# A fused eight-core transformer block: one product for depth net and gate, bias tables padded to 128 partitions, and a new order of steps

**Profile.** One profiled execution on the slowest core, in us unless ns is written; L12 is line 12 of the kernel. 1 busy time (PEld: TensorE's weight loads), 2 busy tenths in 40 slices (PEclk: granted clock), 3 DMA queues, 4 the chain that ended last, 5 costly groups with the idle time before them and its releaser, 6 DMA issues.

```text
span 171.3 us, 2688 instructions; the slowest of 8 cores (168.7 to 171.3 us)
## 1 busy us (share of the span) xinstructions
PE 158.5 (93%) x912; PEld 124.9 (73%) x912; DVE 106.0 (62%) x320; ACT 65.6 (38%) x207; POOL 10.4 (6%) x23
## 2 busy tenths in 40 slices
PE   6787999999999978899999998989978999999992
PEld 6565799799987765467875875458747779989990
DVE  4165646792624662888769995855358523839764
ACT  2015128844033744795058003236136404612220
POOL 5020110000100010100110002000001001000000
PEclk9999999999999999999999999999999999999999
DMA  5999999998009897000000001011100000000001
GB/s 121 230 276 324 210 341 320 319 348 308 37 0 279 221 271 212 0 0 4 2 0 0 0 0 61 13 29 63 28 10 2 4 0 0 0 4 0 0 0 61
DMA packets 5988, 17.55 MB, mean 102 GB/s; under 512 B 692, under 2 KB 2776, under 8 KB 5592
## 3 DMA queue, kind: packets, MB, share of 16 engines
q1 hardware_dynamic: 5256, 16.61, 32.7%
q10 hardware_dynamic: 720, 0.79, 1.8%
HBM read 16.61 MB, written 0.78 MB: 102 GB/s over the span
## 4 chain that ended last, share of the span: by engine, by line
PE 72%; DMA 13%; DVE 5%; ACT 4%; issue 2%; ACTq 1%; SPq 1%; DVEq 0%
PE psum L508 66%; DMA rel_rows<-room_late_tile 5%; DMA x_loaded<-in_x_in 4%; DMA room_late_tile<-rel_rows 4%; PE psum L677 3%; PE psum L533 2%; DVE residual_rows_tile L1443 2%; ACT room_late_tile L1041 1%; ACT room_probs_tile L971 1%; SPq L460 1%; PE psum L778 1%; DVE bn_stats_tile L1101 1%; PE psum L797 1%; DVE room_probs_tile L1157 1%; ACTq L1067 0%
## 5 line engine op out<-in xcount | busy, mean ns | idle before, releaser
L508 PE MATMUL psum<-normed_columns_tile,w_slot 128*128 128x128 f32 x256 | 31.2, 277 | 0.0
L508 PEld LDWEIGHTS psum<-normed_columns_tile,w_slot 128*128 128x128 f32 x256 | 30.0, 192 | 0.9 <-issue 0.7
L508 PE MATMUL psum<-w_slot,hidden_columns_tile 128*128 128x256 f32 x128 | 30.1, 382 | 0.5 <-DVE residual_rows_tile L1443 0.5
L949 ACT ACTIVATE hidden_columns_tile<-psum,packed_weights 128x128 f32<-128x128 f32 x64 | 18.3, 369 | 28.4 <-PE psum L508 28.4
L508 PEld LDWEIGHTS psum<-w_slot,hidden_columns_tile 128*128 128x128 f32 x128 | 23.4, 190 | 4.5 <-issue 1.8
L1443 DVE SCALAR_TENSOR_TENSOR residual_rows_tile<-psum,gates_tile,residual_rows_tile 128x256 f32<-128x256 f32 x30 | 14.0, 482 | 3.8 <-PE psum L508 3.1
L508 PE MATMUL psum<-spline_weights,room_late_tile 128*128 128x256 f32 x64 | 14.6, 382 | 0.1
L487 POOL TENSOR_TENSOR rstd_tile<-rstd_tile,minus_half 128x1 f32<-128x1 f32 (+1 forms) x12 | 7.0, 584 | 118.7 <-DVE rstd_tile L1108 118.7
L508 PEld LDWEIGHTS psum<-spline_weights,room_late_tile 128*128 128x128 f32 x64 | 11.8, 190 | 2.0 <-issue 0.5
L508 PE MATMUL psum<-packed_weights,normed_columns_tile 128*128 128x512 f32 (+3 forms) x40 | 10.7, 393 | 1.2 <-ACT normed_columns_tile L891 1.2
L1266 DVE SCALAR_TENSOR_TENSOR x_tile<-psum,gates_tile,x_tile 128x256 f32<-128x256 f32 x8 | 3.9, 483 | 11.8 <-PE psum L508 11.8
(11 more groups left out here) (180 smaller groups left out, 231.7 us busy)
## 6 DMA issues: line engine op xcount, KB each, us to landing
w_slot<-in_units SPq DMA_DIRECT2D x16, 512.0 KB, 8.7
packed_weights<-in_packed SPq DMA_DIRECT2D x1, 2711.5 KB, 28.6
spline_weights<-in_spline_w SPq DMA_DIRECT2D x2, 1024.0 KB, 21.6
packed_weights<-in_packed SPq DMA_DIRECT2D x3, 256.0 KB, 6.6
packed_weights<-in_packed SPq DMA_DIRECT2D x1, 512.0 KB, 11.0
rel_rows<-room_late_tile SPq DMA_DIRECT2D x2, 255.0 KB, 4.6
ctx_columns<-in_ctx_t ACTq DMA_DIRECT2D x2, 128.0 KB, 4.3
packed_weights<-in_packed SPq DMA_DIRECT2D x2, 128.0 KB, 3.9
```

The source lines that it names most:

```text
L508: return pe.matmul(o, a, b, start=start, stop=stop)
L949: last = nc.scalar.activation(HID[t][n % 2][:, h, :], hidden(t, n)[:, h, :], ACT.Relu, bias=bias[:, h:h + 1])
```

**Old kernel.**

- device time, median of 3 runs: 175.25 us
- lowest and highest run: 172.3 and 175.33 us
- span of the profiled execution, slowest core: 171.3 us
- spans of the 8 cores: 168.7 to 171.3 us
- TensorE busy: 158.5 us, 93%
- VectorE busy: 106.0 us, 62%
- ScalarE busy: 65.6 us, 38%
- GpSimd busy: 10.4 us, 6%
- chain of waits on TensorE: 72%
- chain of waits on DMA: 13%
- mean granted TensorE clock, by core: 0.996 to 1.000

**Reference program.**

```python
def _L0_ffn_ref(x, gate_w, gate_b, dp_w1, dp_b1, dp_w2, dp_b2, ew1, eb1, ew2, eb2):
    h = jax.nn.relu(xf @ dp_w1 + dp_b1)                      # depth net, 256 -> 128
    entropy = jax.nn.softplus(h @ dp_w2 + dp_b2)[:, 0]       # 128 -> 1
    norm = jnp.clip((entropy - TH_LO) / (TH_HI - TH_LO), 0.0, 1.0)
    k_tok = jnp.clip(jnp.round(MIN_E + norm * (E - MIN_E)).astype(jnp.int32), MIN_E, E)
    logits = xf @ gate_w + gate_b                            # gate, 256 -> 4
    top_logits, top_idx = jax.lax.top_k(logits, E)
    # softmax over the first k_tok of them -> dense_w
    hid = jax.nn.relu(jnp.einsum('td,edh->teh', xf, ew1) + eb1[None, :, :])
    y = jnp.einsum('teh,ehd->ted', hid, ew2) + eb2[None, :, :]
    out = jnp.einsum('te,ted->td', dense_w, y)

def _moa(x, ...):                                            # layer d
    gates = _topk_gates(x @ gate_w, KA)                      # 8 heads, 2 for each token
    q = (jnp.einsum('bsd,edh->bseh', x, q_w) + q_b) * HD ** (-0.5)
    scores = jnp.einsum('bqeh,bkh->beqk', q, k) + rel        # rel: q times a table of 129 offsets
    p = jax.nn.softmax(scores, axis=-1)
    out = jnp.einsum('bqeh,ehd,bqe->bqd', ctx, o_w, gates)
    return out + jnp.einsum('bqe,ed->bqd', gates, o_b)

def _moe_ffn(x, gate_w, w1, b1, w2, b2):                     # layer f, 16 experts
    gates = _topk_gates(x @ gate_w, KF)
    h = jax.nn.relu(jnp.einsum('bsd,edh->bseh', x, w1) + b1)
    out = jnp.einsum('bseh,ehd,bse->bsd', h, w2, gates)
    return out + jnp.einsum('bse,ed->bsd', gates, b2)
```

**Patch.** The depth net's first weight and the gate's weight stand side by side and are one product of 132 columns (`b_gate`). Its end, the bias, the relu, the product with `dp_w2` and the sum, is done on VectorE from rows that are loaded into every partition; ScalarE's relu and TensorE's score product go. The bias tables, the turned gates and the turned one-hots lie in one tile of 128 partitions that GpSimd clears, and their products run over all 128 partitions. Gates are turned by a transpose in place of a product with the identity; layer d sums its two ranks' gates on VectorE first, and turns the sum. All four engines get a new order of steps.

```diff
+DG = P + E0
...
-    ("dp_w1", C * 128), ("dp_w2", 1), ("gate_w", C * E0), ("dp_b1", 1), ("eb1", E0 * HC0), ("bq", C), ("bk", C),
+    ("depth_gate", C * DG), ("eb1", E0 * HC0), ("bq", C), ("bk", C),
...
-CUTS = [0, 256] + [PACK[name][0] for name in ("wq0", "wv0", "dp_w1", "wk", "wq", "base")] + [NPACK]
-
-ROWS, NROWS = places(("bv", 256), ("v_b", KV), ("gate_b", E0), ("dp_b2", 1), ("g", 4))
+CUTS = [0, 256] + [PACK[name][0] for name in ("wq0", "wv0", "depth_gate", "wk", "wq", "base")] + [NPACK]
+
+ROWS, NROWS = places(("dp_b1", P), ("dp_w2", P), ("bv", 256), ("v_b", KV), ("gate_b", E0), ("dp_b2", 1), ("g", 4))
...
-        first_idle keys_a fold_a a_turn/0 values_a a_turn/1 a_scores/0 a_scores/1 a_probs/0 a_probs/1 a_values/0 a_values/1
-        values_c b_turn/0 keys_c b_gate/0 b_turn/1 b_depth_hidden/0 up:0/0 b_depth/0 b_gate/1 b_depth_hidden/1 up:1/0
-        b_depth/1 down:0/0 b_columns/0 up:2/0 b_bias/0 b_columns/1 up:0/1 up:1/1 down:1/0 up:3/0 down:2/0 down:3/0
-        up:2/1 up:3/1 c_turn/0 down:0/1 b_bias/1 c_query/0 down:1/1 c_scores:0/0 c_scores:1/0 down:2/1 c_probs:0/0
-        c_scores:2/0 c_scores:3/0 c_probs:1/0 down:3/1 c_residual/0 c_probs:2/0 c_values:0/0 c_values:1/0 c_probs:3/0
-        c_turn/1 c_values:2/0 c_values:3/0 c_query/1 c_result/0 c_scores:0/1 c_scores:1/1 c_residual/1 kan_turn/0
-        c_probs:0/1 c_scores:2/1 c_probs:1/1 c_scores:3/1 c_values:0/1 c_values:1/1 c_probs:2/1 kan_idle:0/1
-        kan_base/0 c_values:2/1 c_probs:3/1 kan_mm:0/0 c_values:3/1 kan_mm_lower:0/0 c_result/1 kan_mm:1/0
-        kan_mm_lower:1/0 kan_turn/1 kan_idle:0/0 kan_idle:1/1 kan_idle:1/0 d_turn/0 kan_base/1 d_values_gate/0
-        d_keys/0 d_query:0/0 d_query:1/0 d_one_hot/0 kan_mm:0/1 kan_mm_lower:0/1 kan_mm:1/1 kan_mm_lower:1/1
-        d_picked/0 d_columns/0 d_rel:0/0 d_rel:1/0 d_turn/1 d_values_gate/1 d_keys/1 d_query:0/1 d_query:1/1
-        d_one_hot/1 d_columns/1 d_scores/0 scores_idle:0/0 d_picked/1 d_probs:0/0 d_probs:1/0 d_rel:0/1 d_rel:1/1
-        d_values:0/0 d_values:1/0 heads_idle:0/0 d_scores/1 scores_idle:0/1 d_heads:0/0 d_heads:1/0 d_sum:0/0
-        d_sum:1/0 d_probs:0/1 d_probs:1/1 d_values:0/1 d_values:1/1 heads_idle:0/1 f_turn/0 f_gate/0 f_up:0/0
-        d_heads:0/1 d_heads:1/1 d_sum:0/1 f_columns/0 f_down:0/0 f_bias/0 d_sum:1/1 f_up:1/0 f_down:1/0 f_turn/1
-        f_up:2/0 f_gate/1 f_up:0/1 f_up:1/1 f_columns/1 f_up:2/1 f_bias/1 f_down:0/1 f_down:1/1 f_down:2/0 f_down:3/0
-        f_down:2/1 f_down:3/1 f_up:3/1 f_down:4/1 f_down:5/1 f_down:4/0 f_up:3/0 f_down:6/1 f_down:5/0 f_down:7/1
-        f_down:6/0 f_down:8/1 f_down:7/0 f_down:8/0
+        first_idle keys_a fold_a values_a a_turn/0 a_turn/1 a_scores/0 a_scores/1 a_probs/0 a_probs/1 a_values/0
+        a_values/1 keys_c b_turn/0 values_c b_gate/0 up:0/0 up:1/0 b_turn/1 down:0/0 up:0/1 b_columns/0 up:1/1
+        b_bias/0 up:2/0 b_gate/1 down:1/0 up:3/0 down:2/0 down:3/0 up:2/1 b_columns/1 down:0/1 c_turn/0 up:3/1
+        b_bias/1 c_query/0 down:1/1 c_scores:0/0 c_scores:1/0 down:2/1 c_scores:2/0 c_probs:0/0 down:3/1 c_probs:1/0
+        c_scores:3/0 c_residual/0 c_probs:2/0 c_values:0/0 c_values:1/0 c_turn/1 c_probs:3/0 c_query/1 c_values:2/0
+        c_values:3/0 c_scores:0/1 c_result/0 c_scores:1/1 kan_idle:0/0 c_scores:2/1 c_probs:0/1 kan_idle:1/0
+        kan_turn/0 c_scores:3/1 c_probs:1/1 c_residual/1 c_values:0/1 c_values:1/1 c_probs:2/1 kan_base/0 c_probs:3/1
+        c_values:2/1 c_values:3/1 kan_mm:0/0 kan_mm_lower:0/0 c_result/1 kan_mm:1/0 kan_mm_lower:1/0 kan_idle:0/1
+        kan_turn/1 kan_idle:1/1 d_turn/0 kan_base/1 d_values_gate/0 d_query:0/0 d_keys/0 d_query:1/0 kan_mm:0/1
+        d_one_hot/0 kan_mm_lower:0/1 kan_mm:1/1 kan_mm_lower:1/1 d_picked/0 d_rel:0/0 d_rel:1/0 d_turn/1
+        d_values_gate/1 d_query:0/1 d_keys/1 d_query:1/1 d_scores/0 d_columns/0 d_columns/1 d_one_hot/1
+        scores_idle:0/0 d_picked/1 d_probs:0/0 d_probs:1/0 d_rel:0/1 d_rel:1/1 d_values:0/0 d_values:1/0
+        scores_idle:0/1 heads_idle:0/0 d_scores/1 d_heads:0/0 d_heads:1/0 d_sum:0/0 d_sum:1/0 d_probs:0/1 d_probs:1/1
+        heads_idle:0/1 f_turn/0 d_values:0/1 d_values:1/1 f_gate/0 f_up:0/0 f_up:1/0 f_up:2/0 d_heads:0/1 f_columns/0
+        d_heads:1/1 d_sum:0/1 d_sum:1/1 f_down:0/0 f_bias/0 f_up:3/0 f_turn/1 f_down:1/0 f_down:2/0 f_gate/1 f_up:0/1
+        f_up:1/1 f_columns/1 f_down:3/0 f_up:2/1 f_bias/1 f_down:0/1 f_down:1/1 f_down:4/0 f_down:2/1 f_down:3/1
+        f_down:5/0 f_down:4/1 f_up:3/1 f_down:5/1 f_down:6/0 f_down:6/1 f_down:7/1 f_down:7/0 f_down:8/0 f_down:8/1
...
     "POOL": """
-        clear_keys a_power/0 a_power/1 b_power/0 b_power/1 c_power/0 c_power/1 kan_power/0 kan_power/1 src_power/0
-        src_power/1 d_fill/0 d_fill/1 ff_power/0 ff_power/1
+        zero_padding clear_keys a_power/0 a_power/1 b_power/0 b_power/1 c_power/0 c_power/1 kan_power/0 kan_power/1
+        src_power/0 src_power/1 d_fill/0 d_fill/1 ff_power/0 ff_power/1
...
-        BQ = sb("query_bias", [EA, HD])
-        BE = sb("expert_bias", [E0, 256])
-        BO = sb("head_bias", [EA, 256])
-        BF = sb("ff_bias", [EF, 256])
+        NPAD = HD + 3 * 256 + T * (P + RANKS * P)
+        PAD = sb("zero_padded", [P, NPAD])
+        BQ, BE, BO, BF = PAD[:, 0:HD], PAD[:, 128:384], PAD[:, 384:640], PAD[:, 640:896]
+        gT = [PAD[:, 896 + t * P:896 + (t + 1) * P] for t in range(T)]
+        OHT = [PAD[:, 1152 + t * 256:1152 + (t + 1) * 256] for t in range(T)]
...
-            sp.dma_start(BE[:, :], bias_e).then_inc(expert_bias_in, 16)
+            sp.wait_ge(padding_zeroed, 1)
+            sp.dma_start(BE[0:E0, :], bias_e).then_inc(expert_bias_in, 16)
...
+            def zero_padding():
+                nc.gpsimd.memset(PAD[:, :], 0.0).then_inc(padding_zeroed, 1)
...
-            def b_depth_hidden(t):
-                pe.wait_ge(*xT_ready.at(t, COL_B))
-                pe.wait_ge(small_in, 16)
-                for c in range(C):
-                    last = mm(PS[t][:, 2, 0:P], dp_w1[:, c, :], XT[t][:, c, :], c == 0, c == C - 1)
-                last.then_inc(dp_mm.sem, 1)
-
             def b_gate(t):
                 pe.wait_ge(*xT_ready.at(t, COL_B))
                 pe.wait_ge(small_in, 16)
-                rows_of(PS[t][:, 3, 0:E0], XT[t], gate_w).then_inc(logits_mm.sem, 1)
-
-            def b_depth(t):
-                pe.wait_ge(*dp_ready.at(t, 1))
-                pe.wait_ge(*logits_copied.at(t, GATE_B))
-                mm(PS[t][:, 3, 0:1], HT[t][:, :], w("dp_w2")).then_inc(z_mm.sem, 1)
+                rows_of(PS[t][:, 3, 0:DG], XT[t], depth_gate).then_inc(logits_mm.sem, 1)
 
             def gate_columns(k, n):
 
                 def step(t):
                     pe.wait_ge(*gates_ready.at(t, k))
-                    mm(PS[t][0:n, 3, 0:P], gates[t][:, 0:n], ident[:, :]).then_inc(gT_mm.sem, 1)
+                    pe.transpose(PS[t][0:n, 3, 0:P], gates[t][:, 0:n], ident[:, :]).then_inc(gT_mm.sem, 1)
                 return step
 
-            def gate_bias(k, n, loaded, count, weights):
+            def gate_bias(k, loaded, count, weights):
                 def step(t):
                     pe.wait_ge(loaded, count)
                     pe.wait_ge(*gT_ready.at(t, k))
-                    mm(PS[t][:, 3, 0:256], gT[t][0:n, :], weights[:, :]).then_inc(bias_mm.sem, 1)
+                    mm(PS[t][:, 3, 0:256], gT[t], weights).then_inc(bias_mm.sem, 1)
...
-                if e == 0:
-                    pe.wait_ge(*dp_ready.at(t, 1))
-                elif e == 1:
+                if e == 1:
                     pe.wait_ge(*bias_added.at(t, GATE_B))
-                else:
+                elif e > 1:
...
-                pe.wait_ge(*oh_gates.at(t, 1))
-                for r in range(RANKS):
-                    last = mm(PS[t][0:EA, 3, 0:P], OHG[t][:, r, :], ident[:, :], r == 0, r == RANKS - 1)
-                last.then_inc(dgt_mm.sem, 1)
+                pe.wait_ge(*head_gates.at(t, 1))
+                pe.transpose(PS[t][0:EA, 3, 0:P], gates[t][:, 0:EA], ident[:, :]).then_inc(dgt_mm.sem, 1)
 
             def d_picked(t):
                 pe.wait_ge(biases_in, 48)
                 pe.wait_ge(*oht_ready.at(t, 1))
                 pe.wait_ge(*picked.at(t, 2))
-                mm(PS[t][:, 2, 0:RANKS * P], BQ[:, :], OHT[t][:, :], True, False)
+                mm(PS[t][:, 2, 0:RANKS * P], BQ, OHT[t], True, False)
...
-                    mm(PS[t][:, 0, 0:256], gT[t][0:EA, :], BO[:, :], True, False)
+                    mm(PS[t][:, 0, 0:256], gT[t], BO, True, False)
...
-            def b_depth_hidden(t):
-                act.wait_ge(*dp_mm.at(t, 1))
-                nc.scalar.activation(HT[t][:, :], PS[t][:, 2, 0:P], ACT.Relu, bias=w("dp_b1")).then_inc(dp_ready.sem, 1)
...
-                nc.scalar.activation(OHT[t][:, :], PS[t][0:EA, 2, 0:RANKS * P], ACT.Copy).then_inc(oht_ready.sem, 1)
+                nc.scalar.activation(OHT[t][0:EA, :], PS[t][0:EA, 2, 0:RANKS * P], ACT.Copy).then_inc(oht_ready.sem, 1)
...
```

(75 more changed lines are left out.)

**Predicted.** The prediction took TensorE to bound the kernel: savings of about 5.0 us, about 1 us of them hidden behind memory trips, leave 4 us. From 172.3 us (fastest) and 175.25 us (median) before, it forecast 169.2 us, range 166.0 to 172.8.

**Outcome.** Faster: a run takes 3.0% less time than it did.

| | before | after |
|---|---|---|
| device time, median | 175.25 us (5 runs) | 169.39 us (5 runs) |
| lowest and highest run | 172.3 and 175.94 us | 167.42 and 187.18 us |
| span of the profiled execution, slowest core | 171.3 us | 165.9 us |
| spans of the 8 cores, middle | 169.6 us | 164.05 us |
| TensorE busy, middle of the 8 cores | 157.45 us | 151.65 us |

The ratio of after to before is 0.9697, with a 95% interval of 0.963 to 0.9765: faster, by 5.3 us of 174. Executions that a lowered clock disturbed, such as that of 187.18 us with two cores at a mean of 0.84, are left out of every comparison; without it the new kernel's median is 168.5 us.

What follows compares the result with a forecast made beforehand.

Steps and rivals of the forecast that it cites:

- The products that go: On TensorE: separate gate product removed, 1.1 us, and depth score, 0.6 us; widening from 128 to 132 columns under 0.1 us more.
- The new operations on VectorE: Four new small operations replace a trip over ScalarE and TensorE; claimed to cost nothing.
- The turns: Gates turned by transposes on TensorE: columns of both gate layers save about 0.4 us each, the heads' gates 0.8 us.
- the heads' part: Heads' gates, summed on VectorE, go from eight records of 1.2 us to two, 0.8 us less, during the memory trips.
- The padding: Bias products padded to 128 rows: four layers of four records save about 0.46 us each, 1.8 us in all.
- The sum on the path: All TensorE savings together about 5.0 us, of which 4 us lie on the path.
- The hidden part: From 105 to 127 us the end waits for memory trips; heads' columns and one query bias there, about 1 us.
- its two anchors: The times before that the forecast starts from: fastest 172.3 us and median 175.25 us.
- The new order I count as neutral: The engines' new order of steps claimed to change nothing, since TensorE idles only 12.8 us in all.
- way to no gain: New order delays TensorE's reaching the memory trips, or holds its start for the third weight; gives back 4 us: 174 us.

**Why the prediction was nearly right, and where it missed.**

**The main cause.** The kernel is 5.3 us faster (ratio 0.9697) because TensorE, which bounds it, has fewer and cheaper steps. With all changed operations in the old order of steps, the middle core's span fell from 169.6 to 165.1 us and TensorE's busy time from 157.45 to 152.3 us in the profiled executions. With the new order alone and the old operations the kernel took 1.0115 times its time before. Undone one at a time in the new kernel, the padding, the merged product and the turns by transposes cost 1.95, 1.2 and 1.8 us on the middle core, 5 us together. How the gain divides is less sure than the whole: by the ratios of the device times, which go by the slowest core, the same three cost 1.1, 0.7 and 1.0 us, with intervals that all overlap the new kernel's.

**The products that go.** The prediction gave 1.1 us to the gate's own product and 0.6 us to the product for the depth score, and took the widening of the remaining product to cost under 0.1 us. With the separate gate product and the score product put back, TensorE was busy 1.0 to 1.5 us longer, and the span grew by 0.9 to 1.5 us. The mechanism held and the term was too large, by 0.1 to 0.7 us. The new operations on VectorE, 0.29 us and less each, did not show in the time, as forecast.

**The turns.** It took 0.4 us for each of two gate layers and 0.8 us for the heads, 1.6 us in all. The starts of the products show some 0.2 us for each of four turns and 0.75 us for the heads, 1.6 us. It also said that the heads' part would be hidden behind the trips of the relative rows through memory. On one core that was seen, which would leave 0.9 us; but the whole kernel with all gates turned by products again lost 1.4 to 1.8 us in its profiled execution. Where the rest went stays open.

**The padding.** It expected 1.8 us, by taking a bias record from 0.35 us to the 0.235 us of the full products. The group's rows came to 0.30 us a record, which alone would be 0.8 us. But the distance from a bias product to the next fell from some 0.62 to 0.44 us, about 1.5 us over eight of them, and with the tables back at 4, 8 and 16 rows the span grew by 1.6 to 1.95 us. So the size was right in part by luck: the price per record did not come out, and what paid is something that the busy times of the group don't show. The weight loads around a product of few rows did not run ahead of the products (the next load started 0.62 us after the bias product did; beside the padded table, 0.22 us after it).

**The sum on the path.** It set 5.0 us of work and let 1 us be hidden, so 4.0 us. The operations alone gave 4.4 to 4.5 us in the profiled execution, the whole change 5.3 us by the ratio and 5.55 us on the middle core. The hidden part rested on the slowest core's chain of waits, where the end waited for both tiles' trips through memory. On five of the eight cores of the kernel before no such trip is on the chain, so on these the work saved in that stretch was not hidden by one. In the new kernel the trips are on the chain of all eight cores. So the term of 1 us had a premise that held on three cores only. How much of the difference of 1.3 us it explains, and how much the order gave, the runs do not part. That 169.2 us lies beside the measured median of 169.39 us is luck too. The forecast and the 4.0 us imply a kernel before of 173.2 us, and the point halfway between its two anchors, 172.3 and 175.25 us, would have given 169.8 us. The compared executions have a median of 168.5 us, 5.3 us under some 174: a base set too low and a gain set too small made up for each other in part.

**The step that failed: "The new order I count as neutral".** With the old operations the new order cost: ratio 1.0115, interval 1.0034 to 1.0195, of which up to 0.8 us may come from where the depth net's two steps, which the new kernel lacks, were put. With the new operations it came out 1.05 us ahead on the middle core (164.05 against 165.1 us). This has no interval, and the kernel before itself differs by 0.9 us between two sets of executions, so a gain by the order beside the new operations is not shown. With the end of the new kernel put back in the old order the ratio was 0.9633, no worse than with the new end (0.9697), so the end's order shows no gain. The prediction's way to no gain, a time of 174 us, had two parts. The wait at the start for the third weight was 0.3 us at most, on three of eight cores; a wait of up to 1.4 us beside it is for the second weight and is in the kernel before as well. The memory trips were reached earlier and not later: on the slowest core the first tile's rows went out at 101.2 us in place of 105.2 us.

**What to carry to other kernels.**

- Where TensorE is the bound, count what it need not do: a product of 4 columns beside one of 128, a product of one column that VectorE can take as a weighted sum, a turn by a product where a transpose does it. A turn gave some 0.2 us here, and the first two together 1.0 to 1.5 us of TensorE's time, with no wait in return.
- Price a small product by the distance from its start to the next product's start, not by its group's busy time. A table of few rows can be cheaper when it is padded with zeros to the full height (0.44 against 0.62 us here), since the weight loads around it then run ahead.
- Test an order of steps together with the operations that it was made for.
- Read the chain of waits on several cores before work is called hidden. On the slowest core both memory trips held the end; on five of eight none did.
- Before a wait is laid to a new order, look for the same wait in the kernel before. A wait of 1.4 us for a weight at the start seemed new, and stood there before (1.43 us on one core).

**What the runs showed of the hardware.**

The slowest core of the new kernel is 3.1 us behind its lowest, 165.9 against 162.8 us, with the same program. The trip of the first tile's relative rows differed: its write took 5.21 us on core 5 and 4.09 us on core 3. Windows of 2 us, core 5 (columns: window, length, busy us of TensorE, weight loads, VectorE, ScalarE and GpSimd, with counts, then granted clock, DMA share, GB/s):

```profile
108.00:110.00 2.00, 1.80 (x10) 1.16 (x8) 0.58 (x2) 0.23 (x1) 0.00 (x0) 1.00 0.26 74
110.00:112.00 2.00, 0.44 (x2) 0.20 (x2) 0.78 (x4) 1.11 (x5) 0.00 (x0) 1.00 0.00 1
112.00:114.00 2.00, 1.96 (x6) 1.70 (x7) 1.06 (x4) 0.93 (x4) 0.00 (x0) 0.50 0.00 0
114.00:116.00 2.00, 2.00 (x11) 1.89 (x11) 0.04 (x1) 1.07 (x4) 0.40 (x1) 0.65 0.13 47
116.00:118.00 2.00, 2.00 (x11) 1.77 (x10) 1.41 (x6) 1.48 (x6) 0.00 (x0) 1.00 0.26 88
```

Core 3 of the same execution:

```profile
110.00:112.00 2.00, 1.95 (x13) 1.54 (x13) 1.09 (x4) 1.47 (x7) 0.00 (x0) 1.00 0.00 0
112.00:114.00 2.00, 2.00 (x14) 1.82 (x13) 0.53 (x3) 1.94 (x9) 0.40 (x1) 1.00 0.37 135
```

Core 4 of the same execution:

```profile
110.00:112.00 2.00, 0.49 (x3) 0.25 (x3) 0.85 (x5) 1.20 (x5) 0.00 (x0) 1.00 0.00 0
112.00:114.00 2.00, 2.00 (x14) 1.83 (x15) 1.03 (x4) 1.41 (x6) 0.10 (x1) 1.00 0.03 8
```

Core 5's TensorE stood idle for 1.67 us while it waited for the rows. Its granted clock then fell from 1.00 to 0.50, that is from 2.4 to 1.2 GHz, and came back in the window from 114 us. Between 112 and 114 us it has 6 records of products where core 3 has 14. The rows landed 1.7 us later than on core 3 (110.40 against 108.67 us), and the next turn of the first tile, for layer f, began 3.1 us later (125.9 against 122.8 us).

Core 4 tells the two causes apart. Its TensorE stood idle at the same place for 1.55 us, and VectorE took up the late rows at 110.33 us, 0.1 us before core 5. But its granted clock stayed at 1.00, and its turn for layer f began at 124.4 us. So the late transfer cost 1.65 us, about its delay, and the fall of the clock on core 5 another 1.5 us. An idle time of this length is followed by a fall on one core and not on another; what decides it, these runs don't show. The products named `idle`, which nobody reads, did not fill this gap on either core.
